# Down projection of a quantised FFN with fp16 operands and a scale computed on chip

**Profile.** How to read it: one execution, slowest core, us unless ns; L and a number is a source line. 1 busy time by engine, 2 the same in 40 slices (tenths; PEclk the granted TensorE clock), 3 DMA queues, 4 the chain that set the end, 5 groups by cost and what they waited for, 6 DMA issues and landing times.

```text
span 1792.0 us, 25450 instructions
## 1 busy us (share of the span) xinstructions
PE 1659.9 (93%) x10015; PEld 777.7 (43%) x10016; DVE 947.0 (53%) x1779; ACT 743.8 (42%) x1207; POOL 373.0 (21%) x718
## 2 busy tenths in 40 slices
PE   2689999999999999999898789999999999999997
PEld 1233334333333433333343225555555555555554
DVE  4565665667665676655666423364434343524244
ACT  4315654556555466555565443232222222222221
POOL 3202332235222333322342231020000000000000
PEclk7789999999999999999999789999999999999999
DMA  5110221023211222220231543021011011011000
GB/s 179 38 35 7 56 60 48 24 69 93 59 43 48 54 81 68 60 55 20 69 96 46 172 148 118 24 89 59 36 35 42 30 41 44 28 54 47 1 24 24
DMA packets 59175, 104.18 MB, mean 58 GB/s; under 512 B 11440, under 2 KB 11440, under 8 KB 59056
## 3 DMA queue, kind: packets, MB, share of 16 engines
q1 hardware_dynamic: 59056, 102.56, 18.7%
HBM read 51.92 MB, written 25.17 MB: 43 GB/s over the span
## 4 chain that ended last, share of the span: by engine, by line
PE 77%; DVE 9%; ACT 8%; POOL 3%; issue 2%; DMA 1%; ACTq 0%; DVEq 0%; POOLq 0%
PE ps L768 24%; PE ps L697 17%; PE ps L754 13%; PE ps L785 12%; ACT pt L868 5%; PE ps L734 5%; DVE mcol L982 4%; PE ps L710 2%; PE ps L718 2%; POOL rs L1110 1%; DVE st L895 1%; PE ps L664 1%; DVE v L972 1%; POOL pt L1153 1%; ACT stage L854 1%
## 5 line engine op out<-in xcount | busy, mean ns | idle before, releaser
L868 ACT ACTIVATE pt<-ps,nrm 128x512 f32<-128x512 f32 (+1 forms) x640 | 360.0, 645 | 318.9 <-PE ps L734 318.8
L768 PE MATMUL ps<-x2in,gu 128*128 128x512 f16 x2048 | 463.8, 380 | 1.3 <-DVE yt L1024 1.3
L982 DVE TENSOR_REDUCE mcol<-ps 128x1 f32<-128x512 f32 (+3 forms) x768 | 370.0, 546 | 113.8 <-PE ps L718 77.1
L768 PEld LDWEIGHTS ps<-x2in,gu 128*128 128x128 f16 x2048 | 191.2, 98 | 244.6 <-issue 30.0
L1057 DVE SCALAR_TENSOR_TENSOR hf<-ps,usc,sg 128x512 f32<-128x512 f32 x128 | 96.0, 750 | 278.4 <-PE ps L768 273.1
L785 PE MATMUL ps<-wd,hh 128*128 128x512 f32 x512 | 224.1, 438 | 0.0
L785 PE MATMUL ps<-wd,hl 128*128 128x512 f32 x512 | 200.7, 392 | 0.0
L884 ACT ACTIVATE hh<-hf 128x512 fp32r<-128x512 f32 x128 | 80.9, 632 | 256.8 <-DVE hf L1057 243.2
L754 PE MATMUL ps<-pt,ones 128*32 128x512 f32 (+3 forms) x1536 | 170.4, 511 | 16.6 <-POOL pt L1153 16.2
L879 ACT ACTIVATE sg<-ps,gsc 128x512 f32<-128x512 f32 x128 | 87.7, 685 | 234.6 <-PE ps L768 234.6
L1153 POOL TENSOR_SCALAR_AFFINE_SELECT pt<-pt 128x256 f32<-128x256 f32 (+1 forms) x192 | 96.4, 503 | 415.3 <-ACT pt L868 414.2
(11 more groups left out here) (104 smaller groups left out, 1602.2 us busy)
## 6 DMA issues: line engine op xcount, KB each, us to landing
qpack<-stage SPq DMA_DIRECT2D x192, 64.0 KB, 2.0
kpack<-stage SPq DMA_DIRECT2D x192, 64.0 KB, 2.0
xin<-in_x SPq DMA_DIRECT2D x32, 256.0 KB, 2.7
xr<-in_x SPq DMA_DIRECT2D x32, 256.0 KB, 3.0
x1d<-x SPq DMA_DIRECT2D x32, 256.0 KB, 3.2
x2d<-x2s SPq DMA_DIRECT2D x32, 256.0 KB, 2.0
x2in<-x2d SPq DMA_DIRECT2D x8, 1024.0 KB, 5.6
x1in<-x1d SPq DMA_DIRECT2D x8, 1024.0 KB, 5.7
```

Source lines behind the costliest of these rows:

```text
L768: mm = pe.matmul(bk, GU[:, c, m, i * 128:(i + 1) * 128], x2in[:, 1 - k, :, p, c, :], start=p == 0 and c == 0, stop=p == 1 and c == 3)
L868: act.activation(Pt[:, (step - 1) % 2, h, off:512], ps[:, BANK[job], off:512], ACT.Exp, scale=esc).then_inc(s_ex, 1)
L982: mm = dve.tensor_reduce(mcol[:, n % 2, col:col + 1], ps[:, BANK["max", n, i, h], at:at + w], AX.X, ALU.max)
```

**Starting point.**

| what | value |
|---|---|
| median of the timed runs | 1792.65 us |
| the profiled execution | 1793.7 us, span 1792.0 us |
| TensorE (PE) busy | 1659.9 us, 93% |
| VectorE (DVE), ScalarE (ACT), GpSimd (POOL) busy | 53%, 42%, 21% |
| gate and up matmuls (L768) | 2048, 380 ns each by the page |
| their weight loads (fp16) | 98 ns each |
| down matmuls (L785) | 512 with `hh`, 438 ns; 512 with `hl`, 392 ns |
| their weight loads (4 bytes) | 188 ns each |
| a load of 1 MB (`x2in`), issue to landing | 5.6 us |
| chain of waits, by engine | PE 77%, DVE 9%, ACT 8%, POOL 3% |
| TensorE busy, 1300 to 1700 us | 400.00 of 400.00 us, clock granted 1.00 |

**Computes.**

```python
def _dequant(wq, scale):
    return (wq.astype(jnp.float32) - 128.0) * scale[:, None]
Wg = _dequant(gate_w, gate_scale)
Wu = _dequant(up_w, up_scale)
Wd = _dequant(down_w, down_scale)
g = jnp.einsum('bsh,ih->bsi', hidden_state, Wg)
u = jnp.einsum('bsh,ih->bsi', hidden_state, Wu)
h = jax.nn.silu(g) * u
return jnp.einsum('bsi,hi->bsh', h, Wd)
...
x = x + _layernorm(attn(_layernorm(x)))
x = x + _layernorm(ffn(_layernorm(x)))
```

**Modification.**

`hh`, `hl` and the down weights `WD` become fp16. `hf` is divided by a bound: the largest gate scale times the largest up scale times (128 x 512)^2 over 60000. Both scale rows are loaded as broadcasts to all partitions, VectorE takes their maxima, the reciprocal goes into the up scales, and the bound goes back into the down scales.

```diff
+HBOUND = (128.0 * D) ** 2
+HMAX = 60000.0
...
+        rows_at = A.at
         xr = A("xr", [128, 2, 512], F32)
...
+        grow = Map(rows_at)("grow", [128, 2, 2048], F32)
+        assert A.at >= rows_at + 16384
...
+        fsc = A("fsc", [128, 5], F32)
...
-        WD = Bm("wd", [128, 16, 512], F32R)
+        WD = Bm("wd", [128, 16, 512], F16)
...
-        hh = Bm("hh", [128, 4, 512], F32R)
-        hl = Bm("hl", [128, 4, 512], F32R)
+        hh = Bm("hh", [128, 4, 512], F16)
+        hl = Bm("hl", [128, 4, 512], F16)
...
                     sp.dma_start(bv_b[:], bqkv[1024:1536].partition_broadcast(128)).then_inc(d_rows, 16)
+                    for k, scales in enumerate((gs, us)):
+                        sp.dma_start(grow[:, k, :], scales.rearrange("p c -> (p c)").partition_broadcast(128)
+                                     ).then_inc(d_rows, 16)
...
                     else:
+                        e.wait_ge(s_us, 2)
                         if t >= 2:
...
-                    e.wait_ge(s_us, 2)
+                    e.wait_ge(s_us, 7)
...
                 elif kind == "ffn_scales":
-                    e.wait_ge(d_rows, 64)
-                    dve.tensor_scalar(usc[:], usc[:], 1.0 / XS, None, ALU.mult).then_inc(s_us, 1)
+                    e.wait_ge(d_rows, 96)
+                    for k in range(2):
+                        dve.tensor_reduce(fsc[:, k:k + 1], grow[:, k, :], AX.X, ALU.max, apply_absolute_value=True
+                                          ).then_inc(s_us, 1)
+                    e.wait_ge(s_us, 2)
+                    dve.tensor_scalar(fsc[:, 2:3], fsc[:, 0:1], fsc[:, 1:2], HBOUND / HMAX, ALU.mult, ALU.mult
+                                      ).then_inc(s_us, 1)
+                    e.wait_ge(s_us, 3)
+                    dve.tensor_scalar(fsc[:, 3:4], fsc[:, 2:3], 1e-30, None, ALU.max).then_inc(s_us, 1)
+                    e.wait_ge(s_us, 4)
+                    dve.reciprocal(fsc[:, 4:5], fsc[:, 3:4]).then_inc(s_us, 1)
+                    e.wait_ge(s_us, 5)
+                    dve.tensor_scalar(usc[:], usc[:], fsc[:, 4:5], 1.0 / XS, ALU.mult, ALU.mult).then_inc(s_us, 1)
                     dve.tensor_scalar(gsc[:], gsc[:], 1.0 / XS, None, ALU.mult).then_inc(s_us, 1)
...
-                    e.wait_ge(d_rows, 64)
+                    e.wait_ge(d_rows, 96)
...
-                    dve.tensor_tensor(hl[:, n % 4, :], hf[:, n % 2, :], hh[:, n % 4, :].bitcast(F32), ALU.subtract
+                    dve.tensor_tensor(hl[:, n % 4, :], hf[:, n % 2, :], hh[:, n % 4, :], ALU.subtract
                                       ).then_inc(s_hl, 1)
                 elif kind == "scale_out":
                     Tt, s = a
-                    e.wait_ge(d_ds, 16)
+                    if (Tt, s) == (0, 0):
+                        e.wait_ge(d_ds, 16)
+                        dve.tensor_scalar(ds_b[:], ds_b[:], fsc[:, 3:4], None, ALU.mult).then_inc(s_ds, 1)
+                    e.wait_ge(s_ds, 1)
```

More of the change, by code:

```diff
@@ L467, in build @@
         s_cv = [sem(f"s_cv{k}") for k in range(2)]
-        s_g, s_u, s_sg, s_hf, s_hh, s_hl, s_dwn, s_y, s_z2, s_fo = (
-            sem("s_" + name) for name in ("g", "u", "sg", "hf", "hh", "hl", "dwn", "y", "z2", "fo"))
+        s_g, s_u, s_sg, s_hf, s_hh, s_hl, s_dwn, s_ds, s_y, s_z2, s_fo = (
+            sem("s_" + name) for name in ("g", "u", "sg", "hf", "hh", "hl", "dwn", "ds", "y", "z2", "fo"))
         def emptied(use):
```

**Effect.** Run time stayed within half a per cent, down by 0.24%.

The changed kernel takes 1790.19 us (median of 14 runs, 1788.34 to 1792.51) beside 1794.51 us for the kernel before (1791.59 to 1797.62): ratio 0.9976, 95% interval 0.9967 to 0.9984, so 4.3 us less. The profiled execution has a span of 1786.9 us, against 1792.0.

A forecast was written before the change was run, and what follows sets the result against it. TensorE was taken to set the pace once attention is over, with serial waits ahead of it. 1792.65 us - 14 (FFN) + 5 (broadcasts) + 6 (maxima) = 1789.6 us, range 1781 to 1799.

The forecast's parts named there:

- The gain in the FFN: FFN block of 24 matmuls: 5.20 us instead of 5.31 with fp16, about 14 us less over 128 blocks.
- fp16 takes away only the slower weight load: Down matmuls in the FFN: fp16 removes the 188 against 98 ns load and type change, spacing 0.23 to 0.217 us.
- The broadcasts: Ahead of the first projections: two 1 MB broadcasts before the last x load make it land some 6 us later, +5 us.
- the chain behind it: After the last x load: statistics, normalise, transpose and projections run serially, so its later landing costs +5 us.
- The maxima: At 121.50 us, where score matmuls wait for DVE: reducing 2 x 2048 columns plus four small steps, +6 us.
- The fear of a low clock that lasts longer through the matmuls: At both delays: longer TensorE idle keeps the clock low; with 10 us broadcast delay, 12 us gain: 1799 us; slower 0.22.

**Why the prediction was right, and where a step of it was not.**

The forecast was a gain of 14 us in the FFN, less 5 us for two broadcasts ahead of the first projections and 6 us for two maxima on VectorE, in sum 3 us less, 1789.6 us. Measured were 1790.19 us, and a ratio of 0.9976 (0.9967 to 0.9984), 4.3 us less.

**The main cause** of the measured outcome is that the fp16 operands save 14 us in the FFN, and that computing the bound on the chip costs most of it again ahead of attention. With fp16 and a constant bound the kernel took 1781.26 us, ratio 0.9921 (0.9905 to 0.9938). With the computed bound and fp32r operands it took 1808.89 us, ratio 1.0063 (1.0041 to 1.0084). The product of the two is 0.998, the change itself 0.9976. In the profiles the FFN, from its first product to its last, takes 689.1 us before and 675.0 after, and begins 9.3 us later.

**The gain in the FFN: right in size, partly by luck, and wrong in one reason.** The block of 24 matmuls was put at 5.20 us instead of 5.31; it takes 5.180 instead of 5.307 on average, which is 16.2 us over 128 blocks. Near the start, where VectorE's share of the last layernorms limits, TensorE stands idle for 0.37 and then 1.48 us; the granted clock then falls (mean 0.83 over 10 us) and 16 matmuls take 5.31 us instead of 3.62. The forecast had no such loss. That leaves 14.1 us: a block put slightly too long and a loss left out came to the forecast's 14. The step that failed is the reason given, "fp16 takes away only the slower weight load (188 against 98 ns on the page) and the change of type", as far as the load goes. When half of the stationary columns were left out of the fp32r kernel, the load fell to 135 ns and the down matmuls stayed 0.23 us apart. When half of the moving columns were left out, the load stayed at 190 ns and they came 0.12 us apart. So the spacing follows the moving columns and not the load, and what fp16 takes away is 0.014 us of it, 0.230 us against 0.216 at 512 columns. At 256 columns the extra is still about 0.011 us (0.12 against 0.109), so it is not in proportion to the columns; which operand's type costs it stays open.

"TensorE: Matmul & The Clock Gate" of the Trainium skill, section "Back-to-back issue gap", gives N / 2.4 + 2.5 ns at full clock, 216 ns for 512 columns, as the gap of an isolated matmul, and about 131 ns for a stream of weight loads and matmuls. The fp16 matmuls here are such a stream and come 0.216 us apart, so the measurement decides. The same page, section "Weight-path perf modes", says that the fast weight load is on for 128 weights of a type other than FP32; the trace is in line with that, with 98 ns for fp16 and 188 for 4 bytes, but the load is hidden in both cases.

**The broadcasts: +5 us forecast, 5.3 to 5.8 us in the profiles, 5.0 and 7.2 by the medians of two pairs of kernels.** The last x load stood behind 2 MB on the queue; VectorE waited 6.19 us for it instead of 0.43, and the chain behind it was serial as foreseen (ScalarE takes out the first projection at 59.1 us instead of 52.8, and 0.5 of that was there before the broadcasts). The size was again partly luck: the forecast took the 5.6 us in which one load of 1 MB lands for two such loads. The two took 6.9 and 8.9 us to land, overlapping, with the DMA engines full (407 to 434 GB/s). With the two broadcasts issued behind that load, and nothing else changed, the wait was 0.61 us and the kernel took 1783.00 us, ratio 0.9929 (0.9914 to 0.9944), against 0.9976 for the change. The section "Queues, rings and completion order" of the page "DMA: Bandwidth & Descriptors" of the Trainium skill says that each DMA engine consumes descriptors in ring order; the late landing of a load that was issued only 0.5 us later agrees with that.

**The maxima: +6 us forecast, 4.9 us on VectorE and about 4 us where they stand.** Two reductions over 2048 columns took 4.47 us, and the small steps behind them brought VectorE's delay to 4.9. TensorE waited 4.92 us for it. But it was at its low clock (granted 0.50) before the hold and after it. Counted from the first value projection, it had full speed again 2.8 us later than without the maxima, not 4.9, so more of the matmuls behind the hold ran at full speed. With the maxima replaced by a constant the kernel took 1786.28 us, ratio 0.9950 (0.9935 to 0.9965), which is 4.7 us less than the change by the ratios; in the profiles the stretch from the first value projection to the first normalisation of attention is 3.8 us shorter. With the broadcasts moved behind the x load, the kernel with the maxima is only 1.7 us slower than the one with fp16 and a constant bound (1783.00 and 1781.26 us), so over the whole kernel the maxima are priced at 1.7 to 4.7 us. The fear of a low clock that lasts longer through the matmuls was the wrong way round at this place. The length of attention differs by up to 3 us between profiles whose attention code is the same, and the differences go with single falls of the clock: where the changed kernel alone has one, from 229.8 us, it loses 1.7 us, and where the kernel before alone has one, in the stretch from 510 to 518 us (mean clock 0.58), the changed kernel gains 2.2. No run here separates what makes the clock fall there in one execution and not in another, and a finer sum than this can't be had from single profiles.

**What to carry to other kernels.**

When an operand type changes, ask which stream of TensorE sets the spacing before you price it: here 90 ns less of weight load was worth nothing, and 14 ns less of spacing was worth 14 us over 1024 matmuls. A scalar that is needed late is still paid where it is computed: this one was needed after 1080 us, but loaded at 35 and reduced at 127 us, on two serial stretches. Price a large load by the small one that stands behind it on the queue; moving the two broadcasts behind one x load gave back 5 us or more. No run moved the maxima.

**What the runs showed of the hardware that was not expected.**

- fp32r matmuls with 512 moving columns start 0.230 us apart, with 256 columns 0.12 us; fp16 with 512 columns 0.216 us. The spacing did not change when the weight load of a 4-byte tile fell from 188 to 135 ns, and a load of 190 ns did not keep matmuls from starting every 0.12 us. fp16 matmuls with 256 columns are 0.109 us apart, so halving the columns did not halve the extra of fp32r (0.014 and 0.011 us).
- Near the start of the FFN the granted clock fell in the changed kernel after 0.37 and 1.48 us without work with four small matmuls between, and the next 16 matmuls took 1.7 us longer. With fp16 and a constant bound it fell at the same place. It did not fall after 1.29 us in the kernel before, nor after 0.12 and 1.48 us in the kernel with the computed bound and fp32r operands, where the 16 matmuls took 3.63 us. So the 1.48 us alone did not bring it down.
- Holding TensorE for 4.92 us while its clock was already low cost 3.8 us, for the clock came back only 2.8 us later, counted from the first value projection.
- Over attention, single stretches of low clock (from 229.8 to 233.2 us in the changed kernel, another within 510 to 518 us in the kernel before) come in one profile and not in another of the same code, and move two kernels by 1.7 and 2.2 us against each other.
